# A two-layer recurrent block on one core: the input part in packed bf16 products instead of fp32

## The chip, the cores and the metric

The kernel runs on one core of a Trainium2 chip. The metric is the device time of one execution in microseconds. The core's engines run side by side, each with its own queue that it works off in order: TensorE (PE, with its weight loads as PEld), VectorE (DVE), ScalarE (ACT), GpSimd (POOL) and SyncE (SP, which here issues DMAs only).

## The reference

The input x is [16, 128, 128] (batch, time, width). Two layers follow each other. Each is an LSTM over the 128 time steps plus a feed-forward part on its output, and each has a residual:

```
xW = x @ Wx + b                          # 128 x 512: four gates i, f, o, g
each step t: pre = xW[t] + h @ Wh;  i, f, o = sigmoid;  g = tanh
             c = f * c + i * g;  h = o * tanh(c)
x = x + ffn0(h of layer 0)               # routing to one of 64 tiles by argmax, a small spline, layer norm
x = x + ffn1(h of layer 1)               # two matmuls around a 64 x 16 relu network
```

The routing of the first feed-forward part takes an argmax of scores, so the matmuls ahead of it are done at fp32 accuracy, either in fp32 or as products of three bf16 parts of each operand.

## The kernel before

Time is cut into 16 chunks of 8 steps; a chunk holds 8 x 16 = 128 columns (step, batch). Work runs in rounds, 20 of them, and each round in 16 half-steps. An even half-step is one LSTM step of layer 0 for chunk r; an odd one is a step of layer 1 for chunk r-2 (the first two odd ones still finish chunk r-3). So both layers' recurrences are interleaved on the same engines. Layer 0 runs in rounds 0 to 15, layer 1 from half-step 5 of round 2 on. Layer 0's feed-forward part of chunk r-1 and layer 1's of r-3 and r-4 are slotted in between.

There is no planner. Every engine's order is written out by tables at the head of the file (L46 to L66): each names a half-step, and a place in it, at which an instruction is issued. An engine's queue is strictly in that order, and all hand-overs are semaphores.

One LSTM step goes round this loop:

- TensorE, h_part (L467 to L486): 24 products of 128x128 bf16 weights by 128x16 columns. h is held as three bf16 parts, hf's upper half, h_rest's upper half and h_low; the weights as three parts in whb. The products are 3, 2 and 1 per gate, in the order of the parts, so that the first 12 need only hf, the next 8 h_rest, the last 4 h_low.
- ScalarE, gate_tanh (L689), one tanh over all four gates out of PSUM.
- VectorE, mixed (L923) and the cell (L929).
- ScalarE, cell_tanh (L694).
- VectorE, hf (L935) and h_rest (L942).
- GpSimd, third_part (L385), which writes h_low.

The input part x @ Wx is not done step by step: x_part (L461 to L465) multiplies one gate's 128x128 fp32 weights by all 128 columns of a chunk and adds the result into the PSUM bank of that chunk, into which ScalarE has already written the bias (L684). Layer 0's four are issued for the next chunk at half-steps 10 to 13, layer 1's at half-steps 15 and, of the next round, 1, 2 and 3 (the list says 17, 18, 19). A fp32 matmul is recorded as two instructions. Before them x is turned by TensorE (L583, half-step 5) and copied out of PSUM by ScalarE (L729); layer 1's input is turned at L626 (half-step 14) and copied at L743.

GpSimd's queue also holds one_hot (L403, ahead of third_part of half-step 7), x_keep (L418, behind that of half-step 8), x_beta (L426, behind that of 10) and rstd (L410, ahead of that of 11). TensorE turns one_hot at L607 (half-step 8) and gathers the tile's row at L516 (half-step 9). Other bf16 products of full width are the first matmul of layer 1's feed-forward part (L510, six of 128 columns, at half-steps 6 and 7) and the turn of h (L504).

VectorE prepares weights in rounds 0 and 1 in set_up, called once per odd half-step, between layer 0's h_rest and its next mixed.

Of the kernel before, what the change touches and what calls it, by code (L numbers as in the profile page):

```python
# [7 lines left out]
ALU = mybir.AluOpType  # L8
ACT = mybir.ActivationFunctionType
F32 = mybir.dt.float32  # L10
BF16 = mybir.dt.bfloat16
AX_X = mybir.AxisListType.X

B, T, D = 16, 128, 128
# [38 lines left out]
L0_X_AT = [10, 11, 12, 13]  # L53
L1_X_AT = [15, 17, 18, 19]
TURN_H_AT = [5, 6, 7]
# [7 lines left out]
BIAS0_AT, BIAS1_AT = [(2, 1), (3, 1)], [(4, 1), (6, 1)]  # L63
BANKS = [(0, 0), (0, 1), (1, 0), (1, 1)]

TILE_AT, RSTD_AT, KEEP_AT, X_BETA_AT = (7, 0), (11, 0), (8, 1), (10, 1)  # L66
# [6 lines left out]
class Chunk:  # L73
# [5 lines left out]
    def __sub__(self, m):  # L79
        return Chunk(self.k, self.n - m)  # L80

    @property
# [38 lines left out]
def build(nc, io, out):  # L121
    with ExitStack() as ctx:
        def sb(name, shape, dt=F32):
            return ctx.enter_context(nc.sbuf_tensor(name, shape, dt))
# [4 lines left out]
        def sem(name):  # L129
            return ctx.enter_context(nc.semaphore(name))  # L130
# [4 lines left out]

        whb = [sb(f"whb{l}", [D, 3, 4 * D], BF16) for l in range(2)]
        bias3 = sb("bias3", [3, CH])
        bias_p = sb("bias_p", [3, CH], BF16)
# [91 lines left out]
        x1_keep = [sb(f"x1_keep{p}", [TOK, D]) for p in range(2)]  # L230
        x1_t = sb("x1_t", [D, TOK])
        s1 = sb("s1", [2 * M, TOK])
        relus = sb("relus", [2 * M, HALF, TOK])
# [36 lines left out]
        tanh_ready = [sem(f"tanh_ready{l}") for l in range(2)]  # L270
        part_ready = [[sem(f"part{q}_ready{l}") for q in range(3)] for l in range(2)]
        xt_ps_ready, xt_ready, x_beta_ready = sem("xt_ps_ready"), sem("xt_ready"), sem("x_beta_ready")
        scores_ready, tanhs_ready = sem("scores_ready"), sem("tanhs_ready")
# [93 lines left out]
        def _(pool):  # L367
# [20 lines left out]
            def fill(r, half, after):  # L388
# [30 lines left out]
                if (half, after) == X_BETA_AT and r.real:  # L419
# [6 lines left out]
                    nc.gpsimd.tensor_tensor(x_beta[p][:, :], x_tok[p][:, :], beta[:, :], ALU.add).then_inc(x_beta_ready, 1)  # L426

            def body(r):
                for half in range(2 * STEPS):
                    l, s = half % 2, half // 2  # L430
                    c, step_ = lstm1_step(r, s) if l else (r, s)
                    fill(r, half, 0)
                    if c.real:
                        third_part(l, c, step_)
                    fill(r, half, 1)

# [3 lines left out]
        def _(pe):  # L440
# [19 lines left out]

            def x_part(l, p, src, q):  # L461

                g = GATE[q]
                bank = pre[l][p][:, q].rearrange("d s b -> d (s b)")
                pe.matmul(bank, wx[l][:, g * D:(g + 1) * D], src[:, :], start=False, stop=False, skip_group_check=True)  # L465

# [24 lines left out]
            for q in range(4):  # L491
                x_part(0, 0, x_t[0], q)
            pe.wait_ge(lstm0_w_ready, 1)
# [39 lines left out]
            def fill(r, half):  # L533
# [26 lines left out]
                for c, at, bank in ((c0, half, 1 - p), (cx, half + 2 * STEPS, p)):  # L560

                    if c.real and at in L1_X_AT:
                        q = L1_X_AT.index(at)
                        if q == 0:
                            if c.first:
                                pe.wait_ge(l1_w_ready, 2)
                            pe.wait_ge(bias_set[1], c.count(2, 2))
                            pe.wait_ge(x1t_ready, c.count(1, 1))
                        x_part(1, bank, x1_t, q)
                if half == FFN1_END_AT and c2.real:  # L570
# [45 lines left out]
                if half in L0_X_AT and prepare:  # L616

                    q = L0_X_AT.index(half)
                    if q == 0:
                        pe.wait_ge(bias_set[0], r.count(2, 3))  # L620
                        pe.wait_ge(xt_ready, r.count(1, 2))
                    x_part(0, 1 - p, x_t[1 - p], q)
                if half == TURN_X1_AT and c0.real:
# [21 lines left out]
        def _(act):  # L645
# [59 lines left out]
            def fill(r, half, late):  # L705
# [21 lines left out]
                if here == X_T_AT and (r.k is not None or r.n < CHUNKS - 1):  # L727
                    act.wait_ge(xt_ps_ready, r.count(1, 2))
                    nc.scalar.activation(x_t[1 - p][:, :], turn_ps, ACT.Identity).then_inc(xt_ready, 1)  # L729
                if here == H_TOK_AT and c0.real:  # L730
# [10 lines left out]
                if here == X1_T_AT and c0.real:  # L741
                    act.wait_ge(x1t_ps_ready, c0.count(1, 1))
                    nc.scalar.activation(x1_t[:, :], turn_ps, ACT.Identity).then_inc(x1t_ready, 1)  # L743
                if here == S1_AT and c1.real:
# [20 lines left out]
        def _(dve):  # L765
# [78 lines left out]
            tiles = sig_t[:, :].rearrange("d (c j) -> d c j", c=NC)  # L844

            def set_up(n):

                if n == 0:
                    dve.wait_ge(w_bias, 16)
                    nc.vector.tensor_scalar(later[:, 0:1], ident[0:3, 0:1], 1.0, None, ALU.subtract)  # L850
                    ready()
                    done(nc.vector.tensor_scalar(later[:, 1:2], ident[0:3, 2:3], -1.0, None, ALU.mult))
                    part_of_rows(0)
# [294 lines left out]
```

## Time and profile before

| | |
|---|---|
| time, median of 3 runs | 363.55 us (363.54 to 363.65) |
| the profiled execution's own time | 363.38 us |
| its span, first to last instruction | 361.6 us |
| granted TensorE clock | 1.00 throughout (2.4 GHz) |
| busy: TensorE, VectorE, ScalarE, GpSimd | 316.4, 291.6, 207.2, 87.0 us |

The busy time is a sum over the execution; which engine the end waits for changes within a round. Durations of matmuls overlap one another, so what one costs in a dense stream is read from the distance between starts, not from its own duration.

### The profile page before, as it was taken

The numbers are of one execution on the slowest core, as the hardware profiler recorded it, in microseconds if no ns is written. First come the engines' busy times: TensorE is split into PE (matmuls) and PEld (weight loads), VectorE is DVE, ScalarE is ACT, GpSimd is POOL, SyncE is SP. The second block draws the span as 40 slices with busy tenths as digits, with TensorE's granted clock in tenths as the row PEclk, the third lists the DMA queues.
The fourth block names the chain that finished last, engine by engine and source line by source line (L and its number), as shares of the span: only waits on it lengthen the run. The fifth ranks groups of instructions, "written<-read, shape, count | busy, mean of one in ns | idle before, by whom it ended". The sixth has DMA issues, their size and how long they took to land.

```text
span 361.6 us, 17075 instructions
## 1 busy us (share of the span) xinstructions
PE 316.4 (88%) x6807; PEld 283.9 (79%) x6807; DVE 291.6 (81%) x1835; ACT 207.2 (57%) x858; POOL 87.0 (24%) x350
## 2 busy tenths in 40 slices
PE   5456889999999999999999999999999999866541
PEld 4345679899898989898998999898989898755431
DVE  3478777888888888888898888888888888877363
ACT  3424344576766666666666575666666665645343
POOL 1031213131313132222223131313132222211110
DMA  3300000000000000000000000000000000000000
GB/s 87 84 18 1 9 5 10 5 9 5 14 7 5 16 5 16 4 18 4 20 2 19 2 19 2 19 3 4 19 2 21 9 4 10 4 10 1 10 3 15
DMA packets 7864, 4.66 MB, mean 13 GB/s; under 512 B 2639, under 2 KB 7272, under 8 KB 7784
## 3 DMA queue, kind: packets, MB, share of 16 engines
q1 hardware_dynamic: 7624, 3.31, 3.5%
q8 instruction: 53, 0.87, 1.0%
q10 hardware_dynamic: 160, 0.27, 0.2%
q14 instruction: 27, 0.22, 0.2%
HBM read 2.52 MB, written 1.05 MB: 10 GB/s over the span
## 4 chain that ended last, share of the span: by engine, by line
PE 65%; DVE 19%; ACT 8%; issue 3%; SPq 2%; POOL 1%; DMA 1%; ACTq 0%; DVEq 0%
PE pre L483 35%; PE pre L465 18%; DVE mixed L923 4%; ACT gates L689 3%; PE ps_a L498 3%; PE ps_c L516 3%; ACT cell_tanh L694 2%; PE ps_d L573 2%; DVE hf L935 2%; DVE gates L929 2%; ACT pre L684 1%; PE ps_b L626 1%; POOL one_hot L403 1%; DVE inner L1031 1%; PE ps_b L607 1%
## 5 line engine op out<-in xcount | busy, mean ns | idle before, releaser
L483 PEld LDWEIGHTS pre<-hf,whb 128*128 128x128 bf16 x3072 | 124.6, 109 | 50.6 <-DVE hf L935 36.3
L483 PE MATMUL pre<-hf,whb 128*128 128x16 bf16 x3072 | 129.2, 177 | 25.6 <-DVE hf L935 25.3
L385 POOL TENSOR_TENSOR h_low<-h_rest 128x16 bf16<-128x16 f32 x256 | 56.7, 221 | 254.8 <-DVE h_rest L942 254.8
L465 PE MATMUL pre<-x_t,wx 128*128 128x128 f32 x256 | 95.6, 486 | 1.0 <-ACT wx L660 0.6
L694 ACT ACTIVATE cell_tanh<-gates 128x16 f32<-128x16 f32 x256 | 55.0, 215 | 70.0 <-DVE gates L929 63.8
L689 ACT ACTIVATE gates<-pre 128x64 f32<-128x64 f32 x256 | 56.5, 221 | 63.8 <-PE pre L483 56.2
L483 PE MATMUL pre<-h_rest,whb 128*128 128x16 bf16 x2048 | 92.3, 174 | 0.0
L483 PEld LDWEIGHTS pre<-h_rest,whb 128*128 128x128 bf16 x2048 | 74.4, 104 | 0.0
L923 DVE SCALAR_TENSOR_TENSOR mixed<-gates 128x32 f32<-128x32 f32 x256 | 49.9, 195 | 26.5 <-ACT gates L689 23.7
L483 PE MATMUL pre<-h_low,whb 128*128 128x16 bf16 x1024 | 67.5, 176 | 0.0
L465 PEld LDWEIGHTS pre<-x_t,wx 128*128 128x128 f32 x256 | 63.7, 313 | 1.4 <-issue 0.7
L702 ACT ACTIVATE relus<-s,kb,kw 128x128 f32<-128x128 f32 x128 | 60.9, 482 | 0.0
L935 DVE SCALAR_TENSOR_TENSOR hf<-gates,cell_tanh 128x16 f32<-128x16 f32 x256 | 44.3, 173 | 15.3 <-ACT cell_tanh L694 12.0
L929 DVE SCALAR_TENSOR_TENSOR gates<-mixed 128x16 f32<-128x16 f32 x256 | 47.2, 185 | 5.7
L483 PEld LDWEIGHTS pre<-h_low,whb 128*128 128x128 bf16 x1024 | 50.7, 106 | 0.1
L942 DVE TENSOR_TENSOR h_rest<-hf 128x16 f32<-128x16 f32 x256 | 43.9, 172 | 4.4
L1031 DVE SCALAR_TENSOR_TENSOR inner<-relus,kw,inner 128x128 f32<-128x128 f32 x112 | 38.7, 346 | 2.0 <-issue 0.8
L684 ACT ACTIVATE pre<-bias_q 128x256 f32<-128x256 f32 x62 | 22.7, 368 | 0.0
L573 PE MATMUL ps_d<-wout,inner 128*128 128x128 f32 x32 | 12.1, 483 | 4.5 <-DVE inner L1031 4.5
L573 PEld LDWEIGHTS ps_d<-wout,inner 128*128 128x128 f32 x32 | 8.1, 314 | 4.8 <-DVE inner L1031 4.8
L516 PE MATMUL ps_c<-tableb,one_hot_t 64*128 64x193 bf16 x48 | 10.6, 356 | 0.5 <-ACT one_hot_t L735 0.5
L410 POOL TENSOR_TENSOR rstd<-var_eps,minus_half 128x1 f32<-128x1 f32 x16 | 8.8, 549 | 6.4 <-DVE var_eps L1063 6.4
(162 smaller groups left out, 333.3 us busy)
## 6 DMA issues: line engine op xcount, KB each, us to landing
x_tok<-in_x SPq DMA_DIRECT2D x16, 64.0 KB
out_x<-o_tok SPq DMA_DIRECT2D x16, 64.0 KB
wh<-in_L_cond_Wh SPq DMA_DIRECT2D x2, 256.0 KB, 3.2
wx<-in_L_cond_Wx ACTq DMA_DIRECT2D x1, 256.0 KB, 3.8
wx<-in_L_cond_Wx SPq DMA_DIRECT2D x1, 256.0 KB, 4.0
beta<-in_L_ffn_norm_beta SPq DMA_DIRECT2D x1, 64.0 KB, 3.0
gamma<-in_L_ffn_norm_gamma SPq DMA_DIRECT2D x1, 64.0 KB, 3.7
win<-in_L_ffn_Win SPq DMA_DIRECT2D x2, 32.0 KB
```

The lines of the kernel that those rows point to most:

```text
L385: nc.gpsimd.tensor_tensor(h_low[l][p][:, now], h_rest[l][p][:, now], top(h_rest[l][p][:, now]), ALU.subtract).then_inc(part_ready[l][2], 1)
L465: pe.matmul(bank, wx[l][:, g * D:(g + 1) * D], src[:, :], start=False, stop=False, skip_group_check=True)
L483: mm = pe.matmul(pre[l][p][:, q, s], whb[l][:, wp, g * D:(g + 1) * D], h_part_of(l, was, part, before), start=False, stop=True, skip_group ...
L573: pe.matmul(ps_d[:, 0:D], inner[:, :], wout2[:, :], start=True, stop=True).then_inc(ffn1_ps_ready, 1)
L689: nc.scalar.activation(gates[l][:, 0:4 * B].rearrange("d (g b) -> d g b", g=4), pre[l][c.parity][:, :, s], ACT.Tanh).then_inc(gates_ready[ ...
L694: nc.scalar.activation(cell_tanh[l][:, :], gates[l][:, 4 * B:5 * B], ACT.Tanh, scale=0.5).then_inc(tanh_ready[l], 1)
L702: nc.scalar.activation(relus[:, j, :], s1[:, :], ACT.Relu, bias=kb1[:, j:j + 1], scale=kw1[:, j:j + 1]).then_inc(relus_ready, 1)
L923: nc.vector.scalar_tensor_tensor(out=mixed[l][:, :], in0=gates[l][:, B:3 * B], scalar=1.0, in1=gates[l][:, 3 * B:5 * B], op0=ALU.add, op1= ...
L929: nc.vector.scalar_tensor_tensor(out=gates[l][:, 4 * B:5 * B], in0=mixed[l][:, B:2 * B], scalar=0.5, in1=mixed[l][:, 0:B], op0=ALU.mult, o ...
L935: nc.vector.scalar_tensor_tensor(out=hf[l][c.parity][:, s * B:(s + 1) * B], in0=gates[l][:, 0:B], scalar=1.0, in1=cell_tanh[l][:, :], op0= ...
L942: nc.vector.tensor_tensor(h_rest[l][c.parity][:, now], hf[l][c.parity][:, now], top(hf[l][c.parity][:, now]), ALU.subtract).then_inc(part_ ...
L1031: nc.vector.scalar_tensor_tensor(out=inner[:, :], in0=relus[:, j, :], scalar=kw2[:, j:j + 1], in1=inner[:, :], op0=ALU.mult, op1=ALU.add). ...
```

## The change

x_part becomes six bf16 products per gate. The weights are split into three bf16 parts by VectorE (split_wx), in set_up 0 and 1 for layer 0 and 6 and 7 for layer 1, which are half-steps 1, 3, 13 and 15 of round 0. x is split for every chunk: ScalarE writes the upper part beside the fp32 copy, GpSimd the other two by three instructions (a subtraction, a copy, a subtraction), placed behind third_part of half-steps 6, 8 and 9 for layer 0 and of 13, 14 and 15 for layer 1. The first x_part of layer 1 moves from half-step 15 to 16 (the next round's first). Layer 0's first chunk keeps the fp32 products (x_first). The diff, without declarations:

```diff
-L1_X_AT = [15, 17, 18, 19]
+L1_X_AT = [16, 17, 18, 19]
+SPLIT_X_AT, SPLIT_X1_AT = [6, 8, 9], [13, 14, 15]
...
+            def split_x(l, c, src, n):
+                done = c.count(3) if l else c.count(3, -3)
+                if n == 0:
+                    pool.wait_ge(x_high_ready[l], c.count(1, 1) if l else c.count(1))
+                    pool.wait_ge(x1t_ready if l else xt_ready, c.count(1, 1))
+                    nc.gpsimd.tensor_tensor(x_rest[l][:, :], src[:, :], x_parts[l][:, 0], ALU.subtract).then_inc(x_split[l], 1)
+                if n == 1:
+                    pool.wait_ge(x_split[l], done + 1)
+                    nc.gpsimd.tensor_copy(x_parts[l][:, 1], x_rest[l][:, :]).then_inc(x_split[l], 1)
+                if n == 2:
+                    pool.wait_ge(x_split[l], done + 2)
+                    nc.gpsimd.tensor_tensor(x_parts[l][:, 2], x_rest[l][:, :], x_parts[l][:, 1], ALU.subtract).then_inc(x_split[l], 1)
...
                     if c.real:
                         third_part(l, c, step_)
+                    if half in SPLIT_X_AT and (r.k is not None or r.n < CHUNKS - 1):
+                        split_x(0, r + 1, x_t[1 - r.parity], SPLIT_X_AT.index(half))
+                    if half in SPLIT_X1_AT and (r - 1).real:
+                        split_x(1, r - 1, x1_t, SPLIT_X1_AT.index(half))
                     fill(r, half, 1)
...
-            def x_part(l, p, src, q):
+            def x_part(l, p, q):
                 g = GATE[q]
                 bank = pre[l][p][:, q].rearrange("d s b -> d (s b)")
-                pe.matmul(bank, wx[l][:, g * D:(g + 1) * D], src[:, :], start=False, stop=False, skip_group_check=True)
+                for part in range(3):
+                    for wp in range(3 - part):
+                        mm = pe.matmul(bank, wxb[l][:, wp, g * D:(g + 1) * D], x_parts[l][:, part], start=False, stop=False,
+                                       skip_group_check=True)
+                if q == 3:
+                    mm.then_inc(x_parted[l], 1)
...
                             if c.first:
-                                pe.wait_ge(l1_w_ready, 2)
+                                pe.wait_ge(l1_w_ready, 1)
+                                pe.wait_ge(wx_split[1], 4)
                             pe.wait_ge(bias_set[1], c.count(2, 2))
-                            pe.wait_ge(x1t_ready, c.count(1, 1))
-                        x_part(1, bank, x1_t, q)
+                            pe.wait_ge(x_split[1], c.count(3, 3))
+                        x_part(1, bank, q)
...
                     if q == 0:
+                        if r.first:
+                            pe.wait_ge(wx_split[0], 4)
                         pe.wait_ge(bias_set[0], r.count(2, 3))
-                        pe.wait_ge(xt_ready, r.count(1, 2))
-                    x_part(0, 1 - p, x_t[1 - p], q)
+                        pe.wait_ge(x_split[0], r.count(3, 3))
+                    x_part(0, 1 - p, q)
...
                     act.wait_ge(xt_ps_ready, r.count(1, 2))
+                    if not r.first:
+                        act.wait_ge(x_parted[0], r.count(1))
+                    nc.scalar.activation(x_parts[0][:, 0], turn_ps, ACT.Identity).then_inc(x_high_ready[0], 1)
                     nc.scalar.activation(x_t[1 - p][:, :], turn_ps, ACT.Identity).then_inc(xt_ready, 1)
...
+            def split_wx(l, n):
+                if n:
+                    dve.wait_ge(wx_split[l], n)
+                if n == 0:
+                    if l:
+                        dve.wait_ge(wx_split[0], 4)
+                    ins = nc.vector.tensor_copy(wxb[l][:, 0], wx[l][:, :])
+                if n == 1:
+                    ins = nc.vector.tensor_tensor(wx_rest[:, :], wx[l][:, :], wxb[l][:, 0], ALU.subtract)
+                if n == 2:
+                    ins = nc.vector.tensor_copy(wxb[l][:, 1], wx_rest[:, :])
+                if n == 3:
+                    ins = nc.vector.tensor_tensor(wxb[l][:, 2], wx_rest[:, :], wxb[l][:, 1], ALU.subtract)
+                ins.then_inc(wx_split[l], 1)
```

ScalarE's copy of layer 1's input gets the same companion as layer 0's, with x_parted[1] and x_high_ready[1].

## Rows read from the trace of the kernel before

**Rows 1.** The page's part 4: shares of the chain that ended last.

```profile
PE 65%; DVE 19%; ACT 8%; issue 3%; SPq 2%; POOL 1%; DMA 1%; ACTq 0%; DVEq 0%
```

**Rows 2.** Timeline of TensorE, half-steps 8 to 10: start, length, instructions, idle before.

```profile
150.47 0.27 PE L607 MATMUL ps_b<-identb,one_hot 128*128 128x128 bf16 x1 [0.20 <-POOL one_hot L403]
...
151.89 0.49 PE L483 MATMUL pre<-hf,whb 128*128 128x16 bf16 x12
...
152.56 0.77 PE L465 MATMUL pre<-x_t,wx 128*128 128x128 f32 x2
153.12 0.51 PE L483 MATMUL pre<-hf,whb 128*128 128x16 bf16 x12
```

**Rows 3.** The chain in order of time, half-step 7 of the next round: start, length, piece.

```profile
169.37 0.30 POOL one_hot L403
```

**Rows 4.** Timeline of GpSimd, half-steps 6 to 9 and 15.

```profile
149.67 0.22 POOL L385 TENSOR_TENSOR h_low<-h_rest 128x16 bf16<-128x16 f32 x1 [0.77 <-DVE h_rest L942]
150.03 0.29 POOL L403 TENSOR_TENSOR one_hot<-in_cluster,in_local 128x64 bf16<-128x64 f32 x1
...
151.94 0.45 POOL L418 TENSOR_TENSOR x_keep<-x_tok,ffn_const 128x128 f32<-128x128 f32 x1
152.93 0.21 POOL L385 TENSOR_TENSOR h_low<-h_rest 128x16 bf16<-128x16 f32 x1 [0.53 <-DVE h_rest L942]
...
160.33 0.21 POOL L385 TENSOR_TENSOR h_low<-h_rest 128x16 bf16<-128x16 f32 x1 [0.77 <-DVE h_rest L942]
```

**Rows 5.** Timeline of TensorE, half-step 7, with bf16 products of 128 columns.

```profile
187.05 0.49 PE L483 MATMUL pre<-hf,whb 128*128 128x16 bf16 x12
...
187.61 0.27 PE L504 MATMUL ps_c<-identb,h_low 128*128 128x128 bf16 x1
...
187.82 0.37 PE L510 MATMUL ps_d<-h_rest,win2b 128*128 128x128 bf16 x2
188.00 0.31 PE L510 MATMUL ps_d<-h_low,win2b 128*128 128x128 bf16 x1
188.10 0.51 PE L483 MATMUL pre<-hf,whb 128*128 128x16 bf16 x12
```

**Rows 6.** Timeline of TensorE, half-step 15 to the start of 17.

```profile
158.53 0.78 PE L465 MATMUL pre<-x_t,wx 128*128 128x128 f32 x2
159.11 0.50 PE L483 MATMUL pre<-hf,whb 128*128 128x16 bf16 x12
...
160.27 0.35 PE L498 MATMUL ps_a<-score_wb,h_rest 128*128 128x104 bf16 x2
160.42 0.29 PE L498 MATMUL ps_a<-score_wb,h_low 128*128 128x104 bf16 x1
160.51 0.51 PE L483 MATMUL pre<-hf,whb 128*128 128x16 bf16 x12
```

**Rows 7.** Timelines of GpSimd and VectorE around 154.5, and the line's median.

```profile
154.48 0.45 POOL L426 TENSOR_TENSOR x_beta<-x_tok,beta 128x128 f32<-128x128 f32 x1
...
154.54 0.42 DVE L929 SCALAR_TENSOR_TENSOR gates<-mixed 128x16 f32<-128x16 f32 x1
...
L929 DVE SCALAR_TENSOR_TENSOR gates<-mixed x256: 159/174/420, 10.2 to 351.3; 128x16 f32<-128x16 f32 x128
```

**Rows 8.** Groups by line, VectorE: splitting 128x512 weights in three parts.

```profile
L804 DVE TENSOR_TENSOR whb<-wh,whb 128x512 bf16<-128x512 f32 x1 | 0.7, 693 | 0.0
L802 DVE CAST whb<-wh 128x512 bf16<-128x512 f32 x1 | 0.4, 426 | 0.0
```

**Rows 9.** Timeline of VectorE in round 0: mixed after set_up 0, 1 and 6.

```profile
12.86 0.19 DVE L923 SCALAR_TENSOR_TENSOR mixed<-gates 128x32 f32<-128x32 f32 x1 [1.52 <-ACT gates L689]
...
14.88 0.19 DVE L923 SCALAR_TENSOR_TENSOR mixed<-gates 128x32 f32<-128x32 f32 x1 [0.59 <-ACT gates L689]
...
26.33 0.19 DVE L923 SCALAR_TENSOR_TENSOR mixed<-gates 128x32 f32<-128x32 f32 x1
```

**Rows 10.** Groups by line, ScalarE: the copy of layer 1's input.

```profile
L743 ACT ACTIVATE x_t<-ps_b 128x128 f32<-128x128 f32 x16 | 4.4, 276 | 1.3
```

More of the change, by code:

```diff
@@ L80, in __sub__, with __add__ @@
         return Chunk(self.k, self.n - m)
+    def __add__(self, m):
+        return Chunk(self.k, self.n + m)
     @property
@@ L136, in build @@
         whb = [sb(f"whb{l}", [D, 3, 4 * D], BF16) for l in range(2)]
+        wxb = [sb(f"wxb{l}", [D, 3, 4 * D], BF16) for l in range(2)]
+        wx_rest = sb("wx_rest", [D, 4 * D])
         bias3 = sb("bias3", [3, CH])
@@ L231, in build @@
         x1_t = sb("x1_t", [D, TOK])
+        x_rest = [sb(f"x_rest{l}", [D, TOK]) for l in range(2)]
+        x_parts = [sb(f"x_parts{l}", [D, 3, TOK], BF16) for l in range(2)]
         s1 = sb("s1", [2 * M, TOK])
@@ L271, in build @@
         part_ready = [[sem(f"part{q}_ready{l}") for q in range(3)] for l in range(2)]
+        x_high_ready = [sem(f"x_high_ready{l}") for l in range(2)]
+        x_split = [sem(f"x_split{l}") for l in range(2)]
+        wx_split = [sem(f"wx_split{l}") for l in range(2)]
+        x_parted = [sem(f"x_parted{l}") for l in range(2)]
         xt_ps_ready, xt_ready, x_beta_ready = sem("xt_ps_ready"), sem("xt_ready"), sem("x_beta_ready")
@@ L459, in _, with x_first @@
             pe.transpose(ps_c[:, 0:B], cond[:, :], ident[0:B, 0:B]).then_inc(turned0, 1)
-            def x_part(l, p, src, q):
+            def x_first(q):
+                g = GATE[q]
+                pe.matmul(pre[0][0][:, q].rearrange("d s b -> d (s b)"), wx[0][:, g * D:(g + 1) * D], x_t[0][:, :],
+                          start=False, stop=False, skip_group_check=True)
+            def x_part(l, p, q):
                 g = GATE[q]
                 bank = pre[l][p][:, q].rearrange("d s b -> d (s b)")
-                pe.matmul(bank, wx[l][:, g * D:(g + 1) * D], src[:, :], start=False, stop=False, skip_group_check=True)
+                for part in range(3):
[4 more added lines that the diff above has]
+                    mm.then_inc(x_parted[l], 1)
             def h_part(l, c, s, between):
@@ L491, in _ @@
             for q in range(4):
-                x_part(0, 0, x_t[0], q)
+                x_first(q)
             pe.wait_ge(lstm0_w_ready, 1)
@@ L742, in fill @@
                     act.wait_ge(x1t_ps_ready, c0.count(1, 1))
+                    if not c0.first:
+                        act.wait_ge(x_parted[1], c0.count(1))
+                    nc.scalar.activation(x_parts[1][:, 0], turn_ps, ACT.Identity).then_inc(x_high_ready[1], 1)
                     nc.scalar.activation(x1_t[:, :], turn_ps, ACT.Identity).then_inc(x1t_ready, 1)
@@ L844, in _ @@
             tiles = sig_t[:, :].rearrange("d (c j) -> d c j", c=NC)
-            def set_up(n):
+            def split_wx(l, n):
[12 more added lines that the diff above has]
+                ins.then_inc(wx_split[l], 1)
+            def set_up(n):
+                if n in (0, 1):
+                    if n == 0:
+                        dve.wait_ge(wx0_ready, 1)
+                    split_wx(0, 2 * n)
+                    split_wx(0, 2 * n + 1)
+                if n in (6, 7):
+                    if n == 6:
+                        dve.wait_ge(l1_w_ready, 1)
+                    split_wx(1, 2 * (n - 6))
+                    split_wx(1, 2 * (n - 6) + 1)
                 if n == 0:
```

## The prediction

> **What bounds the kernel now.** I read the chain that ended last, then the order of instructions on each engine over one steady round (147 to 167 us; a round lasts 19.3 us, sixteen half-steps), then the groups by line. The chain lies on TensorE for 65% of the span [rows 1]. In a steady round it has two stretches. From half-step 10 to half-step 4 of the next round TensorE issues without a gap: 24 narrow products of h_part, then one fp32 x_part, 1.25 us together (from 151.89 or 153.12 by steps of that size) [rows 2]. From half-step 5 to 9 the end is set by latency: the route steps on VectorE end in in_local, GpSimd forms one_hot (0.30), and only then TensorE's turn of the tile at L607 can run [rows 3]. TensorE shows it as an idle 0.20 us released by one_hot [rows 2]. So a delay of TensorE counts in full in the first stretch, and a delay of one_hot counts in full in the second. Neither gets it back later: the last instruction of one stretch starts the other. What a thing on GpSimd costs is read from its order in that queue [rows 4]: the small third part of h of each half-step (0.21; half-step 6's at 149.67), one_hot ahead of half-step 7's, x_keep (0.45) behind half-step 8's, and half-step 9's third part at 152.93.
>
> **The products themselves.** The change replaces 124 fp32 x_parts by six bf16 products each (4 of 128, those of layer 0's first chunk, stay fp32). The fp32 one takes 0.56 us from its first start to the next h_part's start, 152.56 to 153.12 [rows 2]. bf16 products of 128 columns are in the trace, at L510. From 187.05 to 188.10, 1.05 us, TensorE issued 24 narrow products, one of L504 and three of L510 [rows 5]. The 24 alone take 0.67 (151.89 to 152.56) [rows 2], so the four wide ones cost 0.38, 0.095 each; the three of L510 alone, 187.82 to 188.10, give 0.093. Six are then 0.56 to 0.57, and the second way of counting, two starts in 0.18 us (187.82 to 188.00), gives 0.54. The saving per x_part is thus 0.03 us, between -0.02 and +0.05 on these rows; as a far upper bound I take 0.09: the products of 104 columns of the scores, three starts from 160.27 to 160.51 [rows 6], come 0.08 us apart, and six of them are 0.48. 124 x 0.03 = 3.7 us saved (bounds: 2.5 lost, 11 gained).
>
> A rule speaks for the far bound: the Trainium skill, TensorE: Matmul & The Clock Gate, section "Back-to-back issue gap", gives some 81 ns for each pair of weight load and product at 128 columns. By it, as an estimate, six products are 0.49 us and the saving about 9 us instead of 3.7; the trace shows 93 to 95 ns for the pair [rows 5].
>
> **The wait for the parts of x (layer 0).** TensorE's x_part of half-step 10 now waits for the third split instruction, which stands in GpSimd's queue behind half-step 9's third part. TensorE does half-step 10's h_part with half-step 8's result, so it arrives before GpSimd has even begun that third part: x_part started at 152.56 [rows 2], the third part runs from 152.93 to 153.14 [rows 4]. Then comes the split, 0.45 us by x_keep's row (same engine, same 128x128 subtraction), and 0.15 from the end of a GpSimd instruction to TensorE's start (one_hot ends at 150.32 [rows 4], L607 starts at 150.47 [rows 2]). 152.93 + 0.21 + 0.45 + 0.15 = 153.74, so 1.18 us late. Behind the waiting product are the rest of TensorE's queue, both layers' h_parts with it; nothing there may pass. I take 1.2. It comes in the rounds in which layer 1 runs at half-step 9 and a next chunk is prepared, rounds 2 to 14: 13 x 1.2 = 15.6 us. Low bound 1.0 (a quicker hand-over); high bound 1.5, for the following reason. VectorE's instruction at L929 took 0.42 instead of its 0.17 while GpSimd's x_beta ran, and ended 0.03 us after it [rows 7]. The middle split (half-step 8) and x_keep now run back to back, 151.94 to 152.84, exactly when VectorE makes half-step 9's hf and h_rest, which the third part waits for.
>
> The Trainium skill, SBUF — State Buffer, section "Who interferes with whom", says that a VectorE instruction with two SBUF inputs and a GpSimd instruction that reads SBUF exclude each other for a whole instruction. By that rule each of the 93 new split instructions can hold VectorE for up to 0.45 us; the trace agrees where the two overlap (0.42 for 0.17), and it would move the wait towards 1.5.
>
> **The same wait for layer 1.** x_part of layer 1 is moved from half-step 15 to 16, behind the scores, and the last split stands behind half-step 15's third part, at 160.33 [rows 4]. 160.33 + 0.21 + 0.45 + 0.15 = 161.14 is the start of the first of the four, its end 161.7. The kernel before had done that x_part (at 158.53), half-step 16's h_part and the scores by 160.51, when half-step 17's h_part starts [rows 6]. So TensorE is 1.2 us late there, of which I allow 1.1, since the removal of x_part at 15 leaves h_part of 16 waiting anyway for layer 0's hidden state and that wait lies inside. Rounds 2 to 16: 15 x 1.1 = 16.5 us (bounds 0.7 and 1.4).
>
> **one_hot later.** The first split is queued behind half-step 6's third part: 149.67 + 0.22 = 149.89 to 150.34. one_hot started at 150.03 [rows 4]; it now starts at 150.34, 0.3 later, and is on the chain [rows 3]. 14 rounds (1 to 14) x 0.3 = 4.2 us (bounds 0.2 and 0.5, the latter if VectorE is held as well).
>
> **The weights' parts.** Per layer VectorE gets two casts and two subtractions of 128x512, 0.43 and 0.69 each by the rows of whb, 2.24 us [rows 8]. All are in round 0, where one layer runs and nothing else covers VectorE's work for long. Layer 0's first two fall into the wait for the loads (VectorE idle 1.5 us) and cost nothing; if the loads came sooner they would cost 1.1. The next two add 1.12 where 0.59 is idle ahead of 14.88, so 0.5. Layer 1's come at half-steps 13 and 15, where VectorE is already busy up to the instruction at 26.33, which shows no idle time [rows 9]: 2.24. Together 2.8 (bounds 2.2 and 3.4).
>
> **At nothing:** ScalarE's 31 more copies of 128x128 out of PSUM. They lie beside TensorE's queue, and ScalarE is idle for 154 of the 361.6 us (207.2 busy); uncovered they would cost 0.28 each [rows 10], 9 us at most. The semaphores that let these copies run (the products of the round before) have long fired. No DMA is added or moved.
>
> **The sum.** 15.6 + 16.5 + 4.2 + 2.8 - 3.7 = 35.4 us, on the profiled execution's own 363.38 (span 361.6 and 1.78 around it): 398.8, so 399. The median of the runs shown, 363.55, is 0.17 above the profiled one, which changes nothing. All low ends: 13 + 10.5 + 2.8 + 2.2 - 11 = 17.5, 381. All high ends: 19.5 + 21 + 7 + 3.4 + 2.5 = 53, 417.
>
> **Rivals.** (1) The two waits overlap with waits that are there. After a stall at half-step 16, ScalarE and VectorE would have caught up and the latency stretch of half-steps 5 to 9 would be shorter by as much. For it: VectorE works back to back there. Against: its route steps are written between the h_part results of the same half-steps and can't run ahead. Without layer 1's term the time is 363.4 + 18.9 = 382. Chance 0.15.
> (2) Faster: GpSimd is idle three quarters of the time, its splits are ready before TensorE comes, and six products at 0.08 us save 0.09 each. It decides if GpSimd's last split ends before 152.5, so if half-step 9's third part came 0.9 us earlier against TensorE. Against it stands the order in the queue: that third part needs VectorE's answer to an h_part that ended some 0.6 us before x_part wants to start. 363.4 - 11 + 2.2 + 0 = 354. Chance 0.04.
> (3) The port between VectorE and GpSimd is dearer than I priced it: six splits of 0.45 per round, each holding VectorE on its way to hf, in the stretch of half-steps 5 to 9 too. Another 0.5 us in 14 rounds and the high ends of the waits: 363.4 + 53 = 416. Chance 0.13.
> (4) That it changes nothing by cancelling out: saving at 0.09 and stalls of a third of mine, about 363. Chance 0.02.
>
> **Chances.** The forecast has 0.66, rival 1 0.15, rival 3 0.13, rivals 2 and 4 0.06. The range 381 to 416 holds the likeliest case, rival 1 and the near half of rival 3. What a measurement of this kernel can tell from no change is 0.2%, 0.7 us; faster 0.04, within it 0.02, slower 0.94.
>
> **What would show it.** TensorE idle once per round ahead of the first layer-0 x_part, released by GpSimd's last split, 1.0 to 1.5 us; the same ahead of layer 1's first, 0.6 to 1 us; a share of GpSimd in the chain of 10% or more; a round of about 21.6 us instead of 19.3; groups of 128x128 bf16 products whose starts are 0.09 apart; VectorE instructions of 0.3 to 0.5 us beside the splits. It is wrong if TensorE's idle time in the middle does not grow, or if an x_part of six takes under 0.45 us.

## The result and the profile after

The changed kernel takes 408.75 us (407.82 to 408.89, 4 runs) against 363.57 (363.54 to 363.65, 4 runs): 1.124 times as long, with a 95% interval of 1.122 to 1.125, 45.2 us slower. The profiled execution took 408.89 us, its span is 407.1. The forecast was 399, with a range of 381 to 416.

The page of the changed kernel, part 4, shares of the chain by engine (TensorE had 65% before [rows 1]):

```profile
PE 44%; DVE 27%; issue 8%; ACT 8%; POOL 8%; SPq 2%; DMA 1%; ACTq 0%; POOLq 0%; DVEq 0%
```

GpSimd has grown from 1% to 8% and VectorE from 19% to 27%: TensorE now waits for what they make. Where, the list of waits of the changed kernel tells (who waited for whom: us in total, times, the longest):

```profile
PE pre L526 <- DVE hf L1013: 34.1, 44, 2.1
...
PE pre L505 <- POOL x_parts L454: 24.0, 30, 2.2
...
PE ps_b L651 <- POOL one_hot L417: 7.4, 16, 0.8
```

L454 is the last of GpSimd's three split instructions, L505 the product. The 30 waits are one per chunk and layer, bar one. The first line has grown too (25.3 before): TensorE waits more for hf. A steady round of TensorE shows both (start, length, instructions, idle time before):

```profile
169.81 0.26 PE L651 MATMUL ps_b<-identb,one_hot 128*128 128x128 bf16 x1 [0.46 <-POOL one_hot L417]
...
173.20 0.80 PE L505 MATMUL pre<-x_parts,wxb 128*128 128x128 bf16 x6 [1.16 <-POOL x_parts L454]
173.79 0.51 PE L526 MATMUL pre<-hf,whb 128*128 128x16 bf16 x12
...
178.31 0.45 PE L672 MATMUL ps_b<-ident,x_tok 128*128 128x128 f32 x1
...
180.00 0.49 PE L526 MATMUL pre<-hf,whb 128*128 128x16 bf16 x12 [0.60 <-DVE hf L1013]
...
181.97 0.80 PE L505 MATMUL pre<-x_parts,wxb 128*128 128x128 bf16 x6 [0.38 <-POOL x_parts L454]
182.56 0.51 PE L526 MATMUL pre<-hf,whb 128*128 128x16 bf16 x12
...
187.08 0.77 PE L617 MATMUL ps_d<-wout,inner 128*128 128x128 f32 x2
...
192.19 0.27 PE L651 MATMUL ps_b<-identb,one_hot 128*128 128x128 bf16 x1 [0.45 <-POOL one_hot L417]
```

From one turn of the tile to the next it is 192.19 - 169.81 = 22.38 us; before it was 19.34. The 3.04 us lie as follows, each stretch against the same one before:

- tile turned to the first x_part of layer 0: 3.39 us against 2.09 (150.47 to 152.56 [rows 2]), +1.30. TensorE idles 1.16 of it for x_parts.
- from there to the turn of x1 at half-step 14: 5.11 against 5.04, +0.07 for four x_parts.
- from there to half-step 17's h_part: 4.25 against 2.91 (157.60 to 160.51 [rows 6]), +1.34. Half-step 16's h_part starts 1.69 after the turn instead of 1.51, +0.18 (TensorE idles 0.60 ahead of it, for hf). From its start to the x_part behind the scores it is 1.97 against 1.40 to half-step 17's h_part, +0.57 (idle 0.38, for x_parts). The x_part that moved here takes the last 0.59.
- three more x_parts, to the matmul at half-step 4: 4.52 against 4.44, +0.08.
- the latency stretch, to the next turn of the tile: 5.11 against 4.86, +0.25, one_hot.

GpSimd's queue in the same round (it answers to [rows 4]):

```profile
171.25 0.30 POOL L451 CAST x_parts<-x_rest 128x128 bf16<-128x128 f32 x1
171.52 0.45 POOL L432 TENSOR_TENSOR x_keep<-x_tok,ffn_const 128x128 f32<-128x128 f32 x1
172.43 0.23 POOL L399 TENSOR_TENSOR h_low<-h_rest 128x16 bf16<-128x16 f32 x1 [0.47 <-DVE h_rest L1020]
172.63 0.42 POOL L454 TENSOR_TENSOR x_parts<-x_rest,x_parts 128x128 bf16<-128x128 f32 x1
...
191.31 0.48 POOL L448 TENSOR_TENSOR x_rest<-x_t,x_parts 128x128 f32<-128x128 f32 x1
191.75 0.29 POOL L417 TENSOR_TENSOR one_hot<-in_cluster,in_local 128x64 bf16<-128x64 f32 x1
```

The third part of half-step 9 stands at 172.43, the split behind it runs to 173.05, and TensorE starts at 173.20. And x_rest at 191.31 stands ahead of one_hot at 191.75.

The +0.18 ahead of half-step 16 comes from ScalarE. The chain that ended last shows it, from the turn of x1 on:

```profile
178.81 0.28 ACT x_parts L794
179.08 0.17 ACT x_t L795
179.25 0.38 ACT relus L748
179.63 0.11 ACT cell_tanh L740
179.74 0.02 issue
179.76 0.19 DVE hf L1013
```

The new copy (L794) stands ahead of the old one (L795), and layer 0's cell_tanh is queued behind both. VectorE's hf starts 1.45 us after the turn of x1 (178.31); in the kernel before it was 1.28 (157.60 to 158.88), and VectorE waited for cell_tanh half as long:

```profile
158.88 0.17 DVE L935 SCALAR_TENSOR_TENSOR hf<-gates,cell_tanh 128x16 f32<-128x16 f32 x1 [0.17 <-ACT cell_tanh L694]
```

The page has one thing more. The granted clock was 1.00 throughout before; after, the column falls to about 0.55 from 160 us on. But the busy time of the new products in two stretches (busy us and count on TensorE and its loads, then the granted clock) is the same:

```profile
60.00:70.00 10.00, 3.20 (x24) 2.23 (x24) 1.00 0.04 10
170.00:180.00 10.00, 3.20 (x24) 2.23 (x24) 0.50 0.07 17
```

The round from 102.99 to 125.37, where the column says 1.00, has 22.38 us too (one turn of the tile to the next). So this fall explains none of the 45 us. What it is comes out below.

### The profile page after: what moved, and what is told of

It reads as the page before. It is cut to its first block, busy times and chain, and to the rows that moved or that the text cites. A ratio compares the mean times of both kernels' runs of the same rounds, so it can differ in the third digit from the quotient of the medians.

```text
span 407.1 us, 18261 instructions
## 1 busy us (share of the span) xinstructions
PE 324.0 (80%) x7303; PEld 293.4 (72%) x7303; DVE 304.5 (75%) x1843; ACT 211.7 (52%) x889; POOL 120.0 (29%) x443
## 4 chain that ended last, share of the span: by engine, by line
PE 44%; DVE 27%; issue 8%; ACT 8%; POOL 8%; SPq 2%; DMA 1%; ACTq 0%; POOLq 0%; DVEq 0%
PE pre L526 21%; PE pre L505 16%; DVE hf L1013 4%; DVE mixed L1001 3%; DVE inner L1109 3%; DVE h_rest L1020 3%; POOL x_parts L454 3%; POOL h_low L399 3%; PE ps_c L559 2%; DVE gates L1007 2%; ACT cell_tanh L740 2%; ACT relus L748 2%; ACT gates L735 2%; POOL x_rest L448 2%; PE ps_d L617 1%
## 5 line engine op out<-in xcount | busy, mean ns | idle before, releaser
L526 PEld LDWEIGHTS pre<-hf,whb 128*128 128x128 bf16 x3072 | 119.3, 108 | 54.2 <-DVE hf L1013 47.0
L505 PE MATMUL pre<-x_parts,wxb 128*128 128x128 bf16 x744 | 96.1, 302 | 24.0 <-POOL x_parts L454 24.0
L505 PEld LDWEIGHTS pre<-x_parts,wxb 128*128 128x128 bf16 x744 | 68.6, 134 | 27.9 <-issue 27.8
L1109 DVE SCALAR_TENSOR_TENSOR inner<-relus,kw,inner 128x128 f32<-128x128 f32 x112 | 42.6, 380 | 1.0
L448 POOL TENSOR_TENSOR x_rest<-x_t,x_parts 128x128 f32<-128x128 f32 x31 | 14.1, 454 | 7.7 <-ACT x_t L795 7.7
L617 PE MATMUL ps_d<-wout,inner 128*128 128x128 f32 x32 | 10.8, 435 | 4.5 <-DVE inner L1109 4.5
L454 POOL TENSOR_TENSOR x_parts<-x_rest,x_parts 128x128 bf16<-128x128 f32 x31 | 13.2, 427 | 0.2
```

What stands on the lines that cost most here:

```text
L454: nc.gpsimd.tensor_tensor(x_parts[l][:, 2], x_rest[l][:, :], x_parts[l][:, 1], ALU.subtract).then_inc(x_split[l], 1)
L505: mm = pe.matmul(bank, wxb[l][:, wp, g * D:(g + 1) * D], x_parts[l][:, part], start=False, stop=False, skip_group_check=True)
L526: mm = pe.matmul(pre[l][p][:, q, s], whb[l][:, wp, g * D:(g + 1) * D], h_part_of(l, was, part, before), start=False, stop=True, skip_group ...
L1109: nc.vector.scalar_tensor_tensor(out=inner[:, :], in0=relus[:, j, :], scalar=kw2[:, j:j + 1], in1=inner[:, :], op0=ALU.mult, op1=ALU.add). ...
```

## The experiments

My theory after the traces: GpSimd's queue order makes TensorE wait for the last split of each layer (25.5 us); emptying half-step 15 costs by itself; one_hot comes late; the weights' split costs some 2 us; and the products save nothing. The rivals: that the products or their clock make the difference, that GpSimd's instructions cost by holding VectorE, or that a wait taken away is taken over by the next late thing. Each kernel ran beside the kernel before (363.4 to 363.6 us).

**The products alone.** Parts of x and of the weights are constant tiles, so the input part is not computed and nothing is split.

```diff
-                pe.matmul(bank, wx[l][:, g * D:(g + 1) * D], src[:, :], ...)
+                for part in range(3):
+                    for wp in range(3 - part):
+                        pe.matmul(bank, wxc[:, wp, g * D:(g + 1) * D], x_c[:, part], ...)
```

> The kernel before with its 124 later fp32 input products each replaced by six bf16 products of 128 columns; weights and x parts are constant tiles set once, so the split of x and of the weights is left out and the input part of the result is not computed. Nothing waits and nothing is added on ScalarE, VectorE or GpSimd. Theory from the two traces (an x_part of six takes 0.60 us from start to start against 0.56 to 0.57): 124 x 0.03 = 3.7 us slower, 367 us. Rival, the prediction's own step (0.03 saved each): 360 us. Rival from the price of 0.08 us a product: 353 us.

361.38 us (360.05 to 362.75, 9 runs), ratio 0.994 (0.993 to 0.996): 2.1 us faster, neither 367 nor 353. It is near the 360 of the prediction's own step, but not for its reason, as the timeline shows. It also shows why one price per product can't be given:

```profile
155.23 0.74 PE L477 MATMUL pre<-x_c,wxc 128*128 128x128 bf16 x6
155.81 0.45 PE L496 MATMUL pre<-hf,whb 128*128 128x16 bf16 x12
...
156.50 0.49 PE L477 MATMUL pre<-x_c,wxc 128*128 128x128 bf16 x6
156.83 0.45 PE L496 MATMUL pre<-hf,whb 128*128 128x16 bf16 x12
```

The six products take 0.33 us from start to start here (156.50 to 156.83), and 0.60 elsewhere in the same run.

**The same, read as upper halves.**

```diff
-                        pe.matmul(bank, wxc[:, wp, ...], x_c[:, part], ...)
+                        pe.matmul(bank, wxc[:, wp, ...], x_c[:, part, 1::2], ...)
```

> The same, but the moving operand of the six products is every second bf16 of a tile twice as wide, as the upper halves of h are read (again constant parts, the input part of the result is not computed). In the trace the three products at L510 that read h so (starts 0.087 apart, weight loads of 0.104 us) are quicker than the one that reads the packed h_low (0.10, weight load 0.145). Theory: the packed read is what makes the new products dear, so this one gives 124 x (0.54 - 0.57) = 3 to 5 us less than the kernel before, 359 to 361 us. Rival: the read makes no difference, and the time is that of the run with packed parts.

360.67 us (359.84 to 361.22). It is below the packed run's median by 0.7 us, inside that run's spread, and its six products take the same 0.60 in the slow stretches. The read is not what sets the price; the rival holds. This run shows the switch best. Its TensorE timeline:

```profile
58.73 0.80 PE L477 MATMUL pre<-x_c,wxc 128*128 128x128 bf16 x6
59.33 0.50 PE L496 MATMUL pre<-hf,whb 128*128 128x16 bf16 x12
...
59.98 0.51 PE L477 MATMUL pre<-x_c,wxc 128*128 128x128 bf16 x6
60.33 0.45 PE L496 MATMUL pre<-hf,whb 128*128 128x16 bf16 x12
```

and the same microseconds by windows (TensorE busy, count, granted clock):

```profile
58.00:59.00 1.00, 1.00 (x30) 0.50 0.00 0
59.00:60.00 1.00, 1.00 (x30) 0.74 0.03 8
60.00:61.00 1.00, 1.00 (x36) 1.00 0.21 57
```

With the granted clock at 0.50, which is the 1.2 GHz level, six products take 0.60 us; with it at 1.00, the 2.4 GHz level, 0.35. Before it rose TensorE had issued without a gap from 54.15 us on, with six wide bf16 products in every second group from 56.17; it fell just before 70 us (0.88 in the mean of 69 to 70), after idle gaps of 0.34 and 0.17 us ahead of two h_parts.

**More products.** Three idle ones behind each six.

```diff
+                for extra in range(3):
+                    pe.matmul(bank, wxc[:, extra, ...], x_c[:, extra], ...)
```

> The run with six constant bf16 products per x_part, and three more of the same kind behind each six: 372 products more (the input part of the result is not computed). In the trace of the run with six, stretches with a granted clock of 1.00 after one at 0.50 have the six products in 0.35 us instead of 0.60. Theory: more wide products in a row keep the granted clock up for longer, so that the time does not rise by the work added: 350 to 370 us, and more of the span with short products. Rival: the clock goes its own way and each product costs 0.1 us: 361.4 + 372 x 0.1 = 398 us.

365.00 us (364.01 to 365.46, 6 runs), ratio 1.003 (1.002 to 1.005), where the rival had 398. 372 products more cost 3.6 us over the run with six, 0.01 each. From 100 to 350 us, where the column of both runs moves, the mean granted clock was 0.78 against 0.57. The turn of h, an instruction that no kernel here changes, serves as a gauge (ns, min/median/max). Kernel before:

```profile
L504 PE MATMUL ps_c<-identb,h_rest x16: 267/268/268, 34.5 to 319.8; 128*128 128x128 bf16 x16
```

Run with nine products:

```profile
L520 PE MATMUL ps_c<-identb,h_rest x16: 216/216/268, 34.7 to 321.1; 128*128 128x128 bf16 x16
```

**The splits of x alone.** The kernel before with ScalarE's copy and GpSimd's split_x at the changed kernel's places; fp32 products, no wait on TensorE. The edit is the change's hunks for split_x and for ScalarE.

> The kernel before, fp32 products and all, with ScalarE's second copy and GpSimd's three instructions per chunk and layer at the places of the changed kernel; no TensorE instruction waits for them. Theory: only one_hot comes later, 0.25 to 0.3 us in 14 rounds, 4 us: 367 to 368. Rival: GpSimd's six instructions of 0.3 to 0.45 us hold VectorE on the way to h in the latency stretch: 0.5 us and more a round, 372 us or above.

372.64 us, ratio 1.025 (1.024 to 1.027): 9.1 us, the rival's side. TensorE's rounds grew by 0.7 us. Its chain in order of time, at one_hot:

```profile
153.68 0.08 POOL h_low L394
153.76 0.10 issue
153.86 0.48 POOL x_rest L443
154.34 0.26 POOL one_hot L412
```

The split runs ahead of one_hot, and the turn of the tile comes 5.12 us after the matmul of half-step 4 instead of 4.86. The other 0.4 us are small delays at half-steps 12 and 13 (0.28 in this round, h_part waits for hf and then for h_low; 0.21 in most others) and at 15 and 16 (0.17).

**The same, none ahead of one_hot.**

```diff
-SPLIT_X_AT, SPLIT_X1_AT = [6, 8, 9], [13, 14, 15]
+SPLIT_X_AT, SPLIT_X1_AT = [7, 8, 9], [13, 14, 15]
```

> The run with the splits alone (fp32 products, nothing waits for them; 372.64 us), with layer 0's splits behind the third parts of half-steps 7, 8 and 9 instead of 6, 8 and 9, so that none stands ahead of one_hot. Theory: the 0.27 us that one_hot came late goes in 14 rounds, 3.8 us: 368.8 us. Rival: the cost is all VectorE held by GpSimd and moves along with the instructions: 372 us or more.

369.12 us: 3.5 us come back, as the theory had it (3.8). So of the 9.1 us, 3.5 are one_hot's place and 5.6 the rest. A round of this run is 19.69 us against the 19.31 of most rounds before, and the trace splits the 0.38. 0.17 lie at half-steps 15 and 16: that is ScalarE's new copy, as in the chain above, and not GpSimd. 0.21 lie at half-steps 12 and 13. I put these down to VectorE being held while GpSimd splits, so that hf, rstd and, behind it in GpSimd's queue, h_low come later; no run separates this. In the changed kernel the stretch of those half-steps grew by 0.07 only, the price of its four x_parts: these 0.21 us are not in its round.

What the changed kernel does have of it lies ahead of half-step 9's third part. VectorE's timeline, while L451 and x_keep run:

```profile
171.59 0.40 DVE L1117 SCALAR_TENSOR_TENSOR hidden<-spline,comp 128x16 f32<-128x16 f32 x1 [0.20 <-ACT spline L789]
171.92 0.16 DVE L1013 SCALAR_TENSOR_TENSOR hf<-gates,cell_tanh 128x16 f32<-128x16 f32 x1
```

The kernel before at the same place:

```profile
152.26 0.23 DVE L1039 SCALAR_TENSOR_TENSOR hidden<-spline,comp 128x16 f32<-128x16 f32 x1 [0.20 <-ACT spline L740]
152.41 0.17 DVE L935 SCALAR_TENSOR_TENSOR hf<-gates,cell_tanh 128x16 f32<-128x16 f32 x1
```

From the turn of the tile hf comes after 2.11 us (169.81 to 171.92) instead of 1.94 (150.47 to 152.41), 0.17 later, and this is part of layer 0's 1.30.

**Half-step 15 alone.** The kernel before with the move of one x_part.

```diff
-L1_X_AT = [15, 17, 18, 19]
+L1_X_AT = [16, 17, 18, 19]
```

> The kernel before with one edit: the first x_part of layer 1 moves from half-step 15 to 16. Theory (from the changed kernel's trace, where TensorE idles 0.60 us ahead of half-step 16's h_part, released by hf): the emptied half-step 15 costs 0.6 to 0.75 us in 15 rounds, 9 to 11 us: 373 to 375 us. Rival, as the prediction had it (only 0.1 of it counts beside the wait for the split; by itself it is given back in the latency stretch): 363.5 to 366 us.

371.10 us, ratio 1.021 (1.019 to 1.022): 7.6 us for moving one instruction of unchanged length, 0.5 a round. TensorE's timeline of this run:

```profile
160.49 0.45 PE L626 MATMUL ps_b<-ident,x_tok 128*128 128x128 f32 x1
160.74 0.51 PE L483 MATMUL pre<-hf,whb 128*128 128x16 bf16 x12
...
162.01 0.49 PE L483 MATMUL pre<-hf,whb 128*128 128x16 bf16 x12 [0.44 <-DVE hf L935]
```

Half-step 15 has nothing behind its h_part, so TensorE stands ready for half-step 16 before layer 0's hf is. The x_part there cost nothing: it filled a wait. At 16, behind the scores, it costs its full length. Half-step 16's h_part itself starts 1.52 us after the turn of x1 (160.49 to 162.01), against 1.51 before: the 0.18 of the changed kernel is not the move's. The cost of the move was a little less than the theory's 9 to 11, and far from the rival's 2.5.

**The weights' split alone.** The kernel before with split_wx and its places in set_up.

> The kernel before with VectorE's eight instructions that split the weights of both layers, at the places of the changed kernel; nothing reads them. Prediction's term: 0.5 + 2.24 = 2.8 us: 366.3 us. Rival: covered by waits that are there: within 0.5 us of the kernel before.

365.81 us, ratio 1.006 (1.005 to 1.008): 2.3 us against 2.8.

**The waits alone.** The changed kernel, in which the products read constant tiles and do not wait for the splits; all splits still run.

```diff
-                        mm = pe.matmul(bank, wxb[l][:, wp, ...], x_parts[l][:, part], ...)
+                        mm = pe.matmul(bank, wxc[:, wp, ...], x_c[:, part], ...)
...
-                            pe.wait_ge(x_split[1], c.count(3, 3))
+                            pe.wait_ge(x1t_ready, c.count(1, 1))
...
-                        pe.wait_ge(x_split[0], r.count(3, 3))
+                        pe.wait_ge(xt_ready, r.count(1, 2))
```

> The changed kernel in which TensorE's products read constant parts and so need not wait for the last split; all splits still run at their places (the input part of the result is not computed). Theory: the two waits go, 1.30 us in 13 rounds and 0.57 in 15, 25.5 us: 383 us. Rival: the wait is taken over by the next late thing (h_low behind the split on GpSimd), and less than half comes back: above 396 us.

383.33 us (383.00 to 384.25): 25.4 us come back, the theory's 25.5. The rival falls, though a little is taken over: where no faster stretch of the clock falls in it, a round has 20.68 us (one turn of the tile at 78.44, the next at 99.12), 1.70 less than 22.38, and the two waits were 1.30 + 0.57 = 1.87. The difference lies mostly at half-steps 12 and 13, where the delays of the run with the splits alone come back in part. So the agreement to 0.1 us is closer than its terms.

**Layer 0's wait alone.** The second and third of layer 0's splits move ahead by a half-step.

```diff
-SPLIT_X_AT, SPLIT_X1_AT = [6, 8, 9], [13, 14, 15]
+SPLIT_X_AT, SPLIT_X1_AT = [6, 7, 8], [13, 14, 15]
```

> The changed kernel with one edit: layer 0's splits stand behind the third parts of half-steps 6, 7 and 8 instead of 6, 8 and 9. Theory: TensorE's wait of 1.30 us ahead of layer 0's x_part goes in 13 rounds, 16.9 us: 408.75 - 16.9 = 392 us; layer 1's wait of 0.57 stays. Rival: the split behind half-step 7 holds VectorE or h_low on the chain, and only half comes back: 400 us.

391.13 us: 17.6 us come back from one half-step, against 16.9 expected. Its list of waits has lost half of the line:

```profile
PE pre L505 <- POOL x_parts L454: 9.2, 16, 2.2
```

16 waits, layer 1's, instead of 30.

**A better version, first try.** x's parts are held as h's: upper halves of fp32 tiles read in place, so GpSimd has two instructions per chunk and layer and ScalarE none. x_keep moves behind half-step 9's third part (in the second try too; in the third it is back behind 8's), and in all three tries the weights' split is spread over more half-steps.

```diff
-L0_X_AT = [10, 11, 12, 13]
+L0_X_AT = [11, 12, 13, 15]
-SPLIT_X_AT, SPLIT_X1_AT = [6, 8, 9], [13, 14, 15]
+SPLIT_X_AT, SPLIT_X1_AT = [7, 8], [13, 14]
...
+                        moving = (top(src), top(x_rest[l]), x_low[l][:, :])[part]
```

> The changed kernel reworked. x's parts are held as h's are: the products read the upper halves of the fp32 x and of x_rest in place, so that GpSimd has two instructions per chunk instead of three and ScalarE none. They stand behind the third parts of half-steps 7 and 8 for layer 0, 13 and 14 for layer 1, ahead of the products' turn; x_keep moves behind half-step 9's. Layer 0's products are at 11, 12, 13 and 15, so that 15 is filled again; the weights' split is spread over half-steps with idle time on VectorE. Theory: both waits, the empty half-step 15 and most of the setup go; left are the products (124 x 0.03 dearer), GpSimd's hold on VectorE (0.2 a round) and the gain of the short products: 360 to 366 us. Rival: the two GpSimd instructions cost as much as three did (9 us): 370 us.

375.94 us, a miss: 12.4 us slower than the kernel before. The two waits are gone, but I had filled half-step 15 by emptying 10. Its chain in order of time:

```profile
157.54 1.52 PE pre L519 x48
159.06 0.65 PE pre L500 x6
159.72 0.83 PE pre L519 x24
160.55 0.65 PE pre L500 x6
161.20 0.90 PE pre L519 x24
```

48 narrow products take 1.52 us instead of 1.25, and the next two groups 0.83 and 0.90 instead of 0.63, each waiting for its hidden state. The place at half-step 10 was filling a wait as well: an empty half-step cost at both places that were tried.

**Second try: order by part.** Half-steps 10 and 15 take the upper part of two gates, which needs no split.

```diff
-L0_X_AT = [11, 12, 13, 15]
+L0_X_AT = [10, 11, 12, 13]
-L1_X_AT = [16, 17, 18, 19]
+L1_X_AT = [15, 17, 18, 19]
-SPLIT_X_AT, SPLIT_X1_AT = [7, 8], [13, 14]
+SPLIT_X_AT, SPLIT_X1_AT = [7, 8], [15, 16]
...
+                for q in (0, 1) if at % 2 == 0 else (2, 3):
+                    for part in (0,) if at < 2 else (1, 2):
```

> The run with upper halves read in place, reworked once more: the products are ordered by part and not by gate. Half-steps 10 and 15 take the upper part for two gates (six products, which need no split), 11 and 17 for the other two, 12, 18 and 13, 19 the other parts; so half-step 15 keeps its products as in the kernel before, and GpSimd's two instructions for layer 1 stand behind the third parts of 15 and of the next round's first half-step. Theory: no wait, no empty half-step: the time of the run with constant parts read as upper halves (360.7 us), plus 0.3 for the weights and up to 2 for GpSimd's hold on VectorE: 361 to 363 us, at or just below the kernel before. Rival: GpSimd's instructions in the stretch that TensorE bounds cost as in the run with the splits alone, half of its 9 us: 366 us.

362.94 us (360.10 to 365.19, 10 runs), ratio 0.999 (0.996 to 1.002). The whole change now costs nothing, and gains nothing that can be told: the spread of 5 us is the clock's, which rises in some stretches and not in others.

**Third try: splits behind 9 and 10.**

```diff
-SPLIT_X_AT, SPLIT_X1_AT = [7, 8], [15, 16]
+SPLIT_X_AT, SPLIT_X1_AT = [9, 10], [15, 16]
```

> The run with the products ordered by part, with layer 0's two splits behind the third parts of half-steps 9 and 10 and x_keep back behind 8's. Theory: no GpSimd instruction of the splits stands in the stretch that ends at one_hot or in VectorE's work ahead of half-step 10: up to 0.1 us a round less, 361 to 362 us. Rival: the place makes no difference that can be told from the spread of 360 to 365 us.

363.27 us (361.83 to 364.68), ratio 0.999 (0.998 to 1.001). The rival: no difference that the spread lets through. No version here beats the kernel before.

## Why the prediction was right, and where it was not

The direction and the first mechanism were right; the sum was 9.8 us short (35.4 against 45.2), and several of its terms were mis-sized or missing. By the runs, and by the 3.04 us that a round of the changed kernel is longer:

| term | predicted | measured alone | per round of the changed kernel |
|---|---|---|---|
| the two waits for the splits | 15.6 + part of 16.5 | 25.4 | 1.30 + 0.57 |
| emptied half-step 15 | the rest of 16.5 | 7.6 | 0.59 |
| one_hot | 4.2 | 3.5 | 0.25 |
| ScalarE's copies | 0 | the rest of the splits' run, 5.6 with VectorE's delays | 0.18 |
| the weights' split | 2.8 | 2.3 | none |
| the products | -3.7 | -2.1 | 0.15 (seven x_parts; the eighth is in the 0.59) |
| sum | 35.4 | 42.3 | 3.04 |

- **Layer 0's wait.** Predicted 1.2 us in 13 rounds, 15.6; the trace has 1.30, and moving the splits by a half-step gave 17.6 back. Right, with its release as predicted: the split behind half-step 9's third part. The 0.1 above is VectorE's hf, later by 0.17 beside the splits, the reason that was given for the high bound.
- **Layer 1's wait.** 1.1 us in 15 rounds, 16.5. The round shows 1.34. The release was right and the time too low; its makeup was not right: I held the empty half-step 15 to lie inside the wait for the split. It costs by itself (7.6 us without any split), and the split's wait adds 0.57 behind it. Together with layer 0's, 32.1 were predicted and 33.0 measured (25.4 + 7.6).
- **ScalarE's copies.** A step that failed. The prediction put them at nothing, since ScalarE is idle for 154 us of the span. But layer 1's new copy stands ahead of layer 0's cell_tanh, on the chain: 0.18 us a round, by 15 rounds some 2.7 us (an estimate from the rows; no run has this copy alone). The reason was the wrong kind: a share of idle time says nothing of what an instruction is queued ahead of.
- **GpSimd's splits.** one_hot's delay was priced at 4.2, and the run that takes it away gives 3.5. VectorE's delays cost some 3 us more where nothing waits for the splits. In the changed kernel they are covered by its waits, all but the 0.17 inside layer 0's.
- **The products.** The other step that failed. At the lower clock level six cost 0.59 to 0.60 us and not 0.56, so they save nothing; they cost 0.03 each, outside my bounds by 0.01. That they still came out 2.1 us ahead by themselves, near the -3.7, is luck: it is due to the clock, which I took as constant at the 1.00 that the column showed. In the changed kernel the new products are at the upper level as often as in that run (302 ns in the mean against 301, medians 314 in both), but its faster stretches shorten only four of its steady rounds by 0.33 us each, as TensorE waits anyway.
- **The weights.** 2.8 predicted, 2.3 measured.
- **Left over.** The single runs add up to 42.3 and the change to 45.2. They are not independent: 0.21 us a round of the splits' run is not in the changed kernel, and the gain of the products alone mostly isn't either. By its own rounds, 14 x 3.04 = 42.6, 2.3 for the weights and 1.3 off for the clock's four faster rounds give 43.6 (an estimate from these rows). The last 1.6 us, in the first and last rounds, are not assigned.

Of the signs named beforehand, the idle ahead of layer 0's x_part (1.16) and the long VectorE instructions came as said. Layer 1's idle was smaller (0.38 for 0.6 to 1), GpSimd's share of the chain 8% for 10, the round longer (22.38 for 21.6) and the new products 0.10 us apart for 0.09.

Rival 1 (the waits overlap with waits that are there) falls with the run without the waits, where 25.4 came back. Rival 2 falls: GpSimd is idle most of the time and still late. Rival 3 was right in kind at one place, the 0.17 inside layer 0's wait, some 2 us in 13 rounds; the 0.5 us more a round that it named for half-steps 5 to 9 did not come, as the latency stretch grew by 0.25, one_hot alone.

The Trainium skill's rule on the shared port (SBUF — State Buffer, "Who interferes with whom") bears on these delays; the trace agrees at the place read (0.40 us at L1117 beside x_keep, against 0.23). The Trainium skill's 81 ns per pair (TensorE: Matmul & The Clock Gate, "Back-to-back issue gap") was not met at either level: 0.10 us at the lower, 0.055 to 0.06 at the higher.

## What to carry to other kernels

In a queue that is worked off in order, ask of every added instruction what it stands behind and not how busy its engine is: a split of 0.42 us on an engine that was idle three quarters of the time cost 17 us, since it stood behind an instruction that itself began some 0.5 us after TensorE could have started. A copy of 0.28 us on ScalarE, idle for over 40% of the time, cost 0.18 us a round, since a step of the recurrence was queued behind it. An instruction that fills a wait is free where it stands and costs its length elsewhere, so look at what a move leaves empty. Operands in parts can be ordered by part, so that the first products need only the part that is there.

## What the runs showed of the hardware

- TensorE's granted clock stood at its lower level for nearly all of the kernel before, though its column read 1.00; where a column never moves, compare one instruction's duration with a run in which it does (268 and 216 ns for the same 128x128 bf16 product).
- With 372 more wide bf16 products the mean of 100 to 350 us was 0.78 instead of 0.57, and they cost 0.01 us each. So in this kernel a product on the lower level was not priced by its own length alone.
- Kernels in which the clock was seen to switch spread by up to 5 us (360.1 to 365.2), most by 1 to 3, the kernel before by 0.1 to 0.6.
- GpSimd's three 128x128 instructions took 0.45, 0.30 (a cast) and 0.43 us, and TensorE started 0.14 to 0.15 us after the last ended.
